# A fourth buffer of exponentials in the cross attention, value blocks moved between steps, and another order of items in the last stage

**Trace summary.** One profiled execution on the slowest core, in us unless ns is written; L12 is line 12 of the kernel. 1 busy time (PEld: TensorE's weight loads), 2 busy tenths in 40 slices (PEclk: granted clock), 3 DMA queues, 4 the chain that ended last, 5 costly groups with the idle time before them and its releaser, 6 DMA issues. The chain is left out here.

```text
span 358.2 us, 9016 instructions; the slowest of 8 cores (351.9 to 358.2 us)
## 1 busy us (share of the span) xinstructions
PE 300.6 (84%) x3004; PEld 141.3 (39%) x3004; DVE 221.5 (62%) x453; ACT 216.3 (60%) x358; POOL 80.0 (22%) x150
## 2 busy tenths in 40 slices
PE   7578888769988988999898988899997858878883
PEld 2237666433632332333333333234344324444341
DVE  0452956457898868888768986894327493228231
ACT  2066345156457767888786777877972452743854
POOL 5028217316510103010111161250002020203100
PEclk9678999789999999999999999999999695999997
DMA  5997312220122221000000000000000000000001
GB/s 151 316 320 251 91 53 110 102 103 13 30 76 104 107 108 42 2 3 2 2 0 3 3 3 0 2 3 3 2 0 2 1 2 0 3 0 3 3 0 32
DMA packets 6669, 18.34 MB, mean 51 GB/s; under 512 B 912, under 2 KB 2912, under 8 KB 6624
## 3 DMA queue, kind: packets, MB, share of 16 engines
q1 hardware_dynamic: 6128, 17.59, 14.6%
q10 hardware_dynamic: 496, 0.16, 0.2%
HBM read 15.84 MB, written 1.90 MB: 50 GB/s over the span
## 5 line engine op out<-in xcount | busy, mean ns | idle before, releaser
L1150 DVE TENSOR_REDUCE mpart<-slot 128x2 f32<-128x802 f32 x128 | 121.8, 990 | 23.8 <-PE slot L936 22.7
L1104 ACT ACTIVATE pT<-slot 128x1024 f32<-128x1024 f32 (+1 forms) x104 | 104.2, 1023 | 18.3 <-PE slot L948 17.3
L963 PE MATMUL acc<-pT,v 128*9 128x256 f32 (+1 forms) x832 | 64.2, 381 | 0.0
L936 PE MATMUL slot<-Kst,Qu 64*128 64x401 f16 x256 | 43.4, 336 | 8.5 <-ACT pT L1104 5.0
L948 PE MATMUL slot<-Qs,Kst 64*128 64x256 bf16 (+1 forms) x416 | 40.8, 273 | 3.3 <-DVE mpart L1150 2.6
L936 PEld LDWEIGHTS slot<-Kst,Qu 64*128 64x128 bf16 x256 | 14.0, 93 | 36.6 <-issue 34.6
L948 PEld LDWEIGHTS slot<-Qs,Kst 64*128 64x128 f16 (+1 forms) x416 | 14.3, 95 | 32.0 <-issue 29.5
L1745 DVE TENSOR_REDUCE c_nmax<-lring 128x2 f32<-128x256 f32 (+1 forms) x32 | 16.0, 549 | 11.2 <-PE lring L1456 11.1
L963 PEld LDWEIGHTS acc<-pT,v 128*9 128x9 f32 (+1 forms) x832 | 12.5, 88 | 22.3 <-issue 22.0
L1203 POOL TENSOR_TENSOR accS<-accS,rinv 128x256 f32<-128x256 f32 x8 | 5.8, 730 | 66.5 <-ACT rinv L1084 63.1
L483 DVE SCALAR_TENSOR_TENSOR vs<-pv,tscale,bvb 128x256 f32<-128x256 f32 x32 | 13.9, 476 | 9.1 <-PE pv L307 9.1
(11 more groups left out here) (350 smaller groups left out, 485.6 us busy)
## 6 DMA issues: line engine op xcount, KB each, us to landing
Kst<-kscr SPq DMA_DIRECT2D x32, 200.1 KB
xnat<-in_x_rows_dram SPq DMA_DIRECT2D x4, 512.0 KB, 11.8
xcols<-in_x_cols_dram SPq DMA_DIRECT2D x4, 512.0 KB, 14.2
ctxT<-in_ctx_cols_dram SPq DMA_DIRECT2D x2, 800.5 KB, 10.8
kscr<-khl SPq DMA_DIRECT2D x4, 400.2 KB
wt<-in_weights_dram SPq DMA_DIRECT2D x1, 576.0 KB, 15.3
cm<-in_const_mats_dram SPq DMA_DIRECT2D x1, 512.0 KB, 13.5
wp<-in_wp_dram SPq DMA_DIRECT2D x2, 256.0 KB, 9.6
```

What stands on the lines that cost most here:

```text
L936: ins = mm(slot("PAIR", n)[:, o, 0:UCOL], Qu[b][64 * o:64 * o + 64, 2 * q + i, P * half:P * half + P], keys.Kst[b][64 * o:64 * o + 64, 2 * ...
L963: ins = mm(acc[32 * i:32 * i + HD + 1, 0:L], keys.v9[b][0:r, kt, 4 * q + i, :], pT[s % PBUF][0:r, i % 2, L * (i // 2):L * (i // 2) + L], s ...
L1104: activation(pT[s % PBUF][0:r, :, :], slot("SCORES", s)[0:r, :, :], ACT.Exp).then_inc(exp_done, 1)
L1150: v.tensor_reduce(mpart[gr % 2][:, half, 2 * i:2 * i + 2, c], slot("PAIR", n)[:, :, 0:UCOL], AX.X, ALU.max)\
```

**Starting point.**

- median of 3 runs: 360.34 us (358.58 to 361.20)
- the profiled execution's own time: 359.75 us
- its span on the slowest core (core 4 of 8): 358.2 us (the eight: 351.9 to 358.2)
- mean granted TensorE clock, core 4: 0.941 of full speed
- busy over the span: PE 300.6 us (84%), DVE 221.5 (62%), ACT 216.3 (60%), POOL 80.0 (22%)
- exponentials `pT`, first to last start: 102.9 to 263.6 us
- last stage's first TensorE item: 271.6 us

**Reference program.**

```python
def _L0_xattn_ref(x_query, x_context, Wq, Wkv, Wp, bp, ln_g, ln_b):
    q = (x_query @ Wq).reshape(B, Nq, 16, 8).transpose(0, 2, 1, 3)
    kv = (x_context @ Wkv).reshape(B, Nc, 2, 16, 8)
    k, v = kv[:, :, 0].transpose(0, 2, 1, 3), kv[:, :, 1].transpose(0, 2, 1, 3)
    q, k = layernorm(q, ln_g, ln_b) * SCALE, layernorm(k, ln_g, ln_b)
    attn = softmax(einsum('bhqd,bhkd->bhqk', q, k))
    return einsum('bhqk,bhkd->bhqd', attn, v).transpose(0, 2, 1, 3).reshape(B, Nq, 128) @ Wp + bp

x = x + _L0_attn_ref(_layernorm(x), ...)
x = x + _L0_xattn_ref(_layernorm(x), ctx_1024, ...)
x = x + _L0_ffn_ref(_layernorm(x), w_gate, w_up, w_down)    # blocks of 16 rounded to FP4, gate/up/down
x = x + _L1_attn_ref(_layernorm(x), ...)                    # h = lam * h + (1 - lam) * x_t
x = x + _L1_xattn_ref(ctx_1024, ctx_1024, _layernorm(x), Wk, Wv, Wq, Wo)   # causal
x = x + _L1_ffn_ref(_layernorm(x), ...)                     # tanh of three products
```

**Change tried.** A fourth buffer `pT[3]` lies in the memory of `kU[0]` and `kU[1]`, which the keys' preparation has done with by then (a wait on its counter guards the first use). `PATTERN` gives step 7 of a group no values product and step 8 two, and moves one pair from step 10 to step 9; the values' index is now counted from the V's of the pattern. Two of the query transposes (`STACKS`) come a step earlier. Side items of row 0 in `BESIDE` and the items of the last stage stand in another order: of the last stage, a first CMAX pair of group 1 goes ahead of the quantisation, GATE and UP of both tiles follow each other, and single CDEN, CEXP, CSHIFT items move by some places. The work itself is the same.

```diff
--- before.py
+++ after.py
@@ -107,7 +107,8 @@
     def __init__(self, nc, g, ctx):
         sb = lambda n, s, d=F32: ctx.enter_context(nc.sbuf_tensor(n, s, d))
         self.nc, self.g = nc, g
-        self.kU, self.krs = ([sb(f"{t}{i}", [P, KCH]) for i in range(4)] for t in ("kU", "krs"))
+        self.shifted = sb("kU", [P, 4, KCH])
+        self.kU, self.krs = [self.shifted[:, i, :] for i in range(4)], [sb(f"krs{i}", [P, KCH]) for i in range(4)]
         self.ksq, self.kn = ([sb(f"{t}{i}", [P, KCH]) for i in range(2)] for t in ("ksq", "kn"))
         self.khl, self.flat, self.Kst, self.v9 = [], [], [], []
         self.add_batch(ctx)
@@ -709,11 +710,11 @@
 LAG = 3
 WARM = KT + LAG + 1
 VLAG = 2
-PATTERN = ("SPVX", "SPPVX", "SPVX", "SVX", "PSVPX", "SPVPX", "SPVX", "SVX", "PSPVX", "SPPVX", "SPVX", "SVXP", "SPVX")
+PATTERN = ("SPVX", "SPPVX", "SPVX", "SVX", "PSVPX", "SPVPX", "SPVX", "SX", "PSVPVX", "SPPVXP", "SVX", "SVXP", "SPVX")
 COPY = 2
 SHIFT_AT, DEN_AT, OUT_AT = 1, 3, 5
-STACKS = (46, 59, 61, 63)
-PBUF = VLAG + 1
+STACKS = (46, 58, 60, 63)
+PBUF = 4
 
 
 def pairs_of(step):
@@ -773,18 +774,19 @@
 
 TAIL = KT * GROUPS
 BESIDE = [
-    (73, ("KNAT", 0)), (74, ("XTOK", 0)), (75, ("XNORM", 0)), (76, ("XAPPLY", 0)), (79, ("XQUANT", (0, 0))),
-    (80, ("XQUANT", (0, 1))), (81, ("XQUANT", (0, 2))), (81, ("XQUANT", (0, 3))), (81, ("XQUANT", (0, 4))),
-    (83, ("XQUANT", (0, 5))), (83, ("XQUANT", (0, 6))), (84, ("XQUANT", (0, 7))), (84, ("XQUANT", (0, 8))),
-    (84, ("XQUANT", (0, 9))), (82, ("KREST", 0)), (86, ("KNAT", 1)), (88, ("XQT", 0)), (89, ("GATE", (0, 0))),
-    (90, ("GATE", (0, 1))), (91, ("UP", (0, 0))), (92, ("UP", (0, 1))), (92, ("SIGMOID", (0, 0))), (93, ("SIGMOID", (0, 1))),
-    (94, ("KREST", 1)), (96, ("HQUANT", (0, 0))), (98, ("HQUANT", (0, 1))), (99, ("HQUANT", (0, 2))), (99, ("HQUANT", (0, 3))),
-    (99, ("HQUANT", (0, 4))), (101, ("HQUANT", (0, 5))), (101, ("HQUANT", (0, 6))), (TAIL + 1, ("HQUANT", (0, 7))),
-    (TAIL + 1, ("HQUANT", (0, 8))), (TAIL + 1, ("HQUANT", (0, 9))), (TAIL - 1, ("CVAL", 0)), (TAIL, ("KSTACK", (0, 0))),
-    (TAIL + 1, ("KSTACK", (0, 1))), (TAIL + 3, ("HQT", (0, 0))), (TAIL + 3, ("HQT", (0, 1))), (TAIL + 3, ("HQT", (0, 2))),
-    (TAIL + 4, ("DOWN", 0)), (TAIL + 5, ("MEAN", (0, 0))), (TAIL + 7, ("VARIANCE", (0, 0))), (TAIL + 9, ("RIN", 0)),
-    (TAIL + 11, ("ROUT", 0)), (TAIL + 6, ("KSTACK", (1, 0))), (TAIL + 8, ("KSTACK", (1, 1))), (TAIL + 12, ("MEAN", (0, 1))),
-    (TAIL + 14, ("VARIANCE", (0, 1))), (TAIL + 16, ("QNATC", 0)), (TAIL + 18, ("QSTACKA", 0)), (TAIL + 18, ("QSTACKB", 0))]
+    (74, ("KNAT", 0)), (73, ("XTOK", 0)), (74, ("XNORM", 0)), (74, ("XAPPLY", 0)), (75, ("XQUANT", (0, 0))),
+    (76, ("XQUANT", (0, 1))), (78, ("XQUANT", (0, 2))), (79, ("XQUANT", (0, 3))), (79, ("XQUANT", (0, 4))),
+    (80, ("XQUANT", (0, 5))), (82, ("XQUANT", (0, 6))), (82, ("XQUANT", (0, 7))), (84, ("XQUANT", (0, 8))),
+    (86, ("XQUANT", (0, 9))), (89, ("KREST", 0)), (84, ("KNAT", 1)), (88, ("XQT", 0)), (89, ("GATE", (0, 0))),
+    (90, ("GATE", (0, 1))), (91, ("UP", (0, 0))), (94, ("UP", (0, 1))), (93, ("SIGMOID", (0, 0))), (95, ("SIGMOID", (0, 1))),
+    (101, ("KREST", 1)), (96, ("HQUANT", (0, 0))), (97, ("HQUANT", (0, 1))), (98, ("HQUANT", (0, 2))),
+    (99, ("HQUANT", (0, 3))), (100, ("HQUANT", (0, 4))), (100, ("HQUANT", (0, 5))), (101, ("HQUANT", (0, 6))),
+    (TAIL - 1, ("HQUANT", (0, 7))), (TAIL - 1, ("HQUANT", (0, 8))), (TAIL - 1, ("HQUANT", (0, 9))), (TAIL, ("CVAL", 0)),
+    (TAIL - 1, ("KSTACK", (0, 0))), (TAIL + 4, ("KSTACK", (0, 1))), (TAIL + 3, ("HQT", (0, 0))), (TAIL + 3, ("HQT", (0, 1))),
+    (TAIL + 3, ("HQT", (0, 2))), (TAIL + 4, ("DOWN", 0)), (TAIL + 5, ("MEAN", (0, 0))), (TAIL + 7, ("VARIANCE", (0, 0))),
+    (TAIL + 9, ("RIN", 0)), (TAIL + 11, ("ROUT", 0)), (TAIL + 5, ("KSTACK", (1, 0))), (TAIL + 8, ("KSTACK", (1, 1))),
+    (TAIL + 12, ("MEAN", (0, 1))), (TAIL + 13, ("VARIANCE", (0, 1))), (TAIL + 15, ("QNATC", 0)), (TAIL + 19, ("QSTACKA", 0)),
+    (TAIL + 19, ("QSTACKB", 0))]
 
 
 def late_in_cross():
@@ -806,7 +808,7 @@
         sb = lambda n, s, d=F32: ctx.enter_context(nc.sbuf_tensor(n, s, d))
         ps = lambda n, s, d=F32: ctx.enter_context(nc.psum_tensor(n, s, d))
         sem = lambda n: g.sem("x_" + n)
-        pT = [sb(f"pT{n}", [P, 2, KCH]) for n in range(PBUF)]
+        pT = [sb(f"pT{n}", [P, 2, KCH]) for n in range(3)] + [keys.shifted[:, 2 * n:2 * n + 2, :] for n in range(PBUF - 3)]
         mpart = [sb(f"mpart{n}", [P, 2, 4, 4]) for n in range(2)]
         emax, eres, zeros = sb("emax", [P, 2, 4]), sb("eres", [P, 2, 4]), sb("ezero", [P, 2, 4])
         accS, rinv = sb("accS", [P, 4, L]), sb("rinv", [P, L])
@@ -840,15 +842,19 @@
         def order(step):
 
             pairs = [("PAIR", n) for n in pairs_of(step)]
-            s, v = score_step(step), score_step(step - VLAG)
+            s = score_step(step)
+            group, j = divmod(step, KT)
+            v = KT * (group - 1) + sum(x.count("V") for x in PATTERN[0:j]) - LAG - VLAG
             out = []
-            for x in PATTERN[step % KT]:
+            for x in PATTERN[j]:
                 if x == "P" and pairs:
                     out.append(pairs.pop(0))
                 elif x == "S" and s >= 0:
                     out.append(("SCORES", s))
-                elif x == "V" and v >= 0:
-                    out.append(("VALUES", v))
+                elif x == "V":
+                    if 0 <= v < KT * GROUPS:
+                        out.append(("VALUES", v))
+                    v += 1
                 elif x == "X":
                     out += side.get(step, [])
             return out
@@ -1101,6 +1107,8 @@
                         r = rows(s % KT)
                         need(act, pv_mm, s - PBUF + 1)
                         act.wait_ge(score_mm, s + 1)
+                        if 3 <= s < PBUF:
+                            act.wait_ge(keys.k_split, 3 * (2 * s))
                         activation(pT[s % PBUF][0:r, :, :], slot("SCORES", s)[0:r, :, :], ACT.Exp).then_inc(exp_done, 1)
                     copy(step)
                     for kind, n in side.get(step - 1, []):
@@ -1257,27 +1265,26 @@
 
     half = lambda kind, n, q, j: [(kind, (n, q, j)), (kind, (n, q, j + 1))]
     return [
-        *half("CMAX", 0, 0, 0), ("XTOK", 1), ("XNORM", 1), *half("CMAX", 0, 0, 2), ("XAPPLY", 1), ("XQUANT", (1, 0)),
-        ("CVAL", 1), ("CSHIFT", (0, 0)), ("XQUANT", (1, 1)), ("XQUANT", (1, 2)), ("XQUANT", (1, 3)), ("XQUANT", (1, 4)),
-        ("XQUANT", (1, 5)), ("XQUANT", (1, 6)), *half("CEXP", 0, 0, 0), ("XQUANT", (1, 7)), ("XQUANT", (1, 8)),
-        *half("CEXP", 0, 0, 2), ("XQUANT", (1, 9)), ("XQT", 1), *half("CMAX", 0, 1, 0), ("GATE", (1, 0)),
-        *half("CMAX", 0, 1, 2), ("UP", (1, 0)), ("SIGMOID", (1, 0)), ("GATE", (1, 1)), *half("CMAX", 0, 2, 0), ("UP", (1, 1)),
-        ("SIGMOID", (1, 1)), ("HQUANT", (1, 0)), ("HQUANT", (1, 1)), ("CSHIFT", (0, 1)), ("HQUANT", (1, 2)),
-        ("HQUANT", (1, 3)), *half("CMAX", 0, 2, 2), ("HQUANT", (1, 4)), ("CVALUE", (0, 0)), *half("CEXP", 0, 1, 0),
-        *half("CEXP", 0, 1, 2), ("HQUANT", (1, 5)), ("HQUANT", (1, 6)), ("CSHIFT", (0, 2)), ("HQUANT", (1, 7)),
-        ("HQUANT", (1, 8)), ("HQUANT", (1, 9)), *half("CEXP", 0, 2, 0), *half("CMAX", 0, 3, 0), ("HQT", (1, 0)),
-        ("HQT", (1, 1)), ("HQT", (1, 2)), ("DOWN", 1), *half("CEXP", 0, 2, 2), *half("CMAX", 0, 3, 2), ("MEAN", (1, 0)),
-        ("CVALUE", (0, 1)), ("VARIANCE", (1, 0)), ("CSHIFT", (0, 3)), ("CDEN", (0, 0)), ("RIN", 1), ("CDEN", (0, 1)),
-        *half("CEXP", 0, 3, 0), *half("CEXP", 0, 3, 2), ("ROUT", 1), ("MEAN", (1, 1)), ("VARIANCE", (1, 1)),
-        ("CVALUE", (0, 2)), ("QNATC", 1), ("CVALUE", (0, 3)), ("QSTACKA", 1), ("QSTACKB", 1), ("CDEN", (0, 2)),
-        ("CDEN", (0, 3)), *half("CMAX", 1, 0, 0), *half("CMAX", 1, 0, 2), *half("CMAX", 1, 1, 0), *half("CMAX", 1, 1, 2),
-        ("COUT", 0), ("CSHIFT", (1, 0)), *half("CMAX", 1, 2, 0), *half("CMAX", 1, 2, 2), ("MEAN", (0, 2)),
-        *half("CMAX", 1, 3, 0), ("CSHIFT", (1, 1)), *half("CEXP", 1, 0, 0), *half("CEXP", 1, 0, 2), *half("CEXP", 1, 1, 0),
-        *half("CEXP", 1, 1, 2), *half("CMAX", 1, 3, 2), ("CSHIFT", (1, 2)), ("CVALUE", (1, 0)), *half("CEXP", 1, 2, 0),
-        *half("CEXP", 1, 2, 2), ("CSHIFT", (1, 3)), ("CDEN", (1, 0)), ("CVALUE", (1, 1)), *half("CEXP", 1, 3, 0),
-        *half("CEXP", 1, 3, 2), ("CDEN", (1, 1)), ("CVALUE", (1, 2)), ("CVALUE", (1, 3)), ("CDEN", (1, 2)), ("CDEN", (1, 3)),
-        ("COUT", 1), ("VARIANCE", (0, 2)), ("MEAN", (1, 2)), ("VARIANCE", (1, 2)), ("FINAL", 0), ("FINAL", 1), ("TOKENS", 0),
-        ("TOKENS", 1)]
+        *half("CMAX", 0, 0, 0), ("XTOK", 1), *half("CMAX", 0, 0, 2), ("XNORM", 1), ("XAPPLY", 1), *half("CMAX", 0, 1, 0),
+        ("XQUANT", (1, 0)), ("CVAL", 1), ("XQUANT", (1, 1)), ("XQUANT", (1, 2)), ("XQUANT", (1, 3)), ("CSHIFT", (0, 0)),
+        ("XQUANT", (1, 4)), ("XQUANT", (1, 5)), ("XQUANT", (1, 6)), *half("CEXP", 0, 0, 0), ("XQUANT", (1, 7)),
```

(17 more changed lines are left out.)

**After the run.** Run time went down by 2.8%.

The kernel after takes 350.01 us (median of 4 runs, 349.10 to 354.92). Its ratio to the kernel before is 0.972, 95% interval 0.967 to 0.976. The profiled execution took 349.10 us, its slowest core 347.6 us.

The account below looks back on a forecast made before the run. It took TensorE as the fullest engine of the cross attention, whose 161 us could shrink only by its idle 9%, about 15 us. Sum: 360.3 - 2 (waits) - 1 (last stage) = 357.4 us, range 353.5 to 362.0.

Parts of the forecast that it names:

- The 2 us: Cross attention: the new pattern takes about 2 us, a fifth, off 11.8 us of TensorE's named waits.
- the 1 us: Last stage, row 1's feed-forward: about 1 us net from GATE and UP one after another.
- The early pair of score maxima: Last stage: the early CMAX pair fills part of TensorE's 1.53 us wait for the shift's split.
- GATE and UP in a row: Row 1's feed-forward: 1.5 to 2 us off GATE to hidden, quantisation delayed 0.76 us by VectorE's reduction.
- The fourth buffer alone: Cross attention: removes nothing, as no ScalarE wait is seen to end on the values' product; only permits the new pattern.
- The other side it named: Step 8: ScalarE short of scores, 0.6 us in each of 8 groups, 365 us; slower by over 1% given 0.14.

Follow-up runs that it names:

- the new first third of the order: Kernel before with only the first 37 items of the last stage's list in the new order (early CMAX pair, GATE and UP in a row): 357.92 us, ratio 0.993.

**Why the prediction was wrong.**

The prediction was a small gain, 360.3 - 2 - 1 = 357.4 us with a range down to 353.5, and the kernel took 350.0 us. The 2 us were for the cross attention, which with the stretch behind it gave 3.3; the 1 us was for the last stage, which gave 5.7.

**The main cause of the result is TensorE's clock in the last stage.** The change shortened that stage from 85.6 to 79.9 us (medians of the eight cores), more than half of the whole gain. Before, the cores spent 10.2 to 17.1 us of it at 1.2 GHz in place of 2.4; after, 0 to 13.7 us, with 3.4 in the median. The new order of the stage, alone in the kernel before, gave this gain: 80.2 us (cores 4 to 7) and 0.982 of the time. Windows from the stage's start, core 3, before and after (us, busy us of PE, PEld, DVE, ACT, POOL, then the granted clock):

```profile
265.00:285.00 20.00, 16.05 (x106) 7.36 (x106) 13.79 (x48) 8.16 (x20) 2.72 (x9) 0.83 0.00 1
285.00:305.00 20.00, 14.73 (x86) 7.73 (x83) 9.26 (x24) 8.72 (x22) 2.22 (x9) 0.74 0.00 1
```

```profile
264.00:284.00 20.00, 14.24 (x113) 6.98 (x114) 16.33 (x56) 10.12 (x24) 3.64 (x13) 1.00 0.00 1
284.00:304.00 20.00, 15.68 (x117) 8.20 (x117) 7.80 (x19) 10.76 (x28) 3.58 (x6) 1.00 0.01 1
```

After, TensorE ran 230 products in these 40 us, before 192, in nearly the same busy time (29.9 and 30.8 us). Its busy share says nothing of this; the column with 0.83 and 0.74 against 1.00 does. That it is mostly the clock, and not a shorter chain of items, was shown by leaving the order alone: the kernel before with 22 more idle-filling products (their results are not used) in the gaps, and every useful item in its old place, spent 80.9 us in the stage and ran at 0.983 of the time before. Its core at full clock, core 4:

```profile
266.00:286.00 20.00, 16.45 (x123) 7.83 (x124) 15.93 (x54) 9.03 (x22) 2.72 (x9) 1.00 0.00 1
286.00:306.00 20.00, 16.88 (x125) 8.83 (x124) 8.31 (x20) 11.93 (x30) 3.65 (x10) 1.00 0.01 1
```

That core took 79.6 us in the old order, the two of the kernel after that kept full clock 79.1 and 79.9. The old order showed it without added products, too. In the kernels with only the pattern or only the side items moved, 3 of 16 cores missed the first fall of the clock and had one of 6.8 us, about 20 us into the stage: they took 81.3, 81.4 and 81.9 us, while the kernel before took 83.7 to 86.6. Two cores with the new order and three buffers had a like stretch from 19 us and took 80.6 us each. So the order in itself is worth between nothing and 1.3 us, and the clock the rest, 4.4 to 5.7 us.

Equal time at half clock is no fair comparison: with 10.2 us of it the old order took 83.7 and the new 81.4 us, with 13.7 us 85.0 to 85.5 and 82.6. But the old order had its first fall 6.5 to 9.5 us into the stage and the new one none before 16 us. Falls at like places leave the 0.7 to 1.3 us above.

The gains of the three parts run alone add up: 1.003 for buffer and pattern, 0.988 for the side items and 0.982 for the last stage's order make 0.973 together, and the kernel after has 0.972.

Step by step:

- **The early pair of score maxima would fill part of TensorE's 1.53 us wait for the shift.** Right as an event: the wait fell to 0.55 us. Its effect was left out: the sum gave it nothing beyond the 1 us, but all eight cores of the kernel before fell to half clock 6.5 to 9.5 us into the stage, 1 to 4 us behind this gap. In the four kernels that had the new first third of the order no core of 32 fell before 16 us into the stage. With six more idle-filling products ahead of the shift the wait was 0.24 us, and no core of eight fell before 37 us. For TensorE the new list differs up to there only by the place of that pair and of the one behind it. The pair was not moved by itself.
- **GATE and UP in a row would save 1.5 to 2 us and the earlier reduction cost 0.76: 1 us net for the last stage.** This is the failed term of the sum: the stage gave 5.7 us, and what the term left out is the clock. The quantisation did end later, by 0.4 us (8.7 against 8.2 us into the stage), and GATE's exponential came 2.0 us earlier (10.9 against 12.9). But with more idle-filling products in the old order it came at 11.0 us too, as on the three cores of the old order without the first fall. The prediction read ScalarE's 3.38 us of idle time ahead of it as an effect of the order. It fell to 1.22 us, but in the old order at full clock it was 1.75 us too, so the clock made 1.6 us of it: four idle-filling products took 1.89 us where they take 1.04 at full clock, and GATE 1.38 where it takes 0.76. The trace before had the row with those 1.89 us, and these windows of core 4, with a granted clock of 0.78 and 0.84. The sum used neither.

```profile
270.00:285.00 15.00, 11.50 (x65) 5.14 (x64) 8.80 (x35) 4.28 (x12) 1.55 (x5) 0.78 0.00 1
285.00:300.00 15.00, 10.45 (x79) 4.96 (x75) 12.27 (x32) 7.59 (x18) 2.49 (x8) 0.84 0.00 1
```

- **About 2 us would come off the cross attention, by the new pattern, out of 11.8 us of TensorE's waits ahead of the pair products and the scores.** The size was close (2.7 us, and 0.6 more behind it; the waits fell by 1.5), but that is partly luck, for the cause was wrong. The buffer and the pattern alone made these waits longer, 12.4 us, and the cross attention too, 161.7 to 163.1 us (162.2 on the one core that kept full clock), with the kernel at 1.003 of the time. The side items of row 0, which the prediction gave no term, did it: moved alone, they shortened the cross attention by 2.0 us and the stretch behind it by 0.6, at 0.988 of the time, with the waits at 11.5 us. The pattern adds 0.7 us to that.
- **The fourth buffer alone would remove nothing and only permit the pattern.** The first half was not run by itself; it rests on the trace before, where no wait ends on the values product. The second half holds in part: the new pattern runs with three buffers too, but the kernel after then has 3.8 us of waits on the values product and a cross attention 1.1 us longer.
- **The other side it named, two values products ahead of the next scores that leave ScalarE short, at 4.8 us.** A loss shows only where the pattern stands alone, at 0.5 us at full clock. The clock can add to it: of the 24 cores in the three kernels with the new pattern, 11 had a fall of 3.4 us in the cross attention, between 194 and 203 us, and none of the 40 cores in the five kernels with the old pattern.

The Trainium skill's page "TensorE: Matmul & The Clock Gate", section "A second HAM failure mode: psum-queue depth-cycling", tells of a kernel in which frequent short idle times between groups of products make TensorE's clock swing between its two levels, at a cost in throughput. The traces agree: the longest wait near the first fall is only 1.53 us, and the clock that the change kept is worth 4.4 to 5.7 us of the last stage.

**What to carry to other kernels.**

Before pricing a new order of a latency-bound stage, read the granted clock of that stage in every core's trace. Where it is under 1.00, many of its products stand in the rows at half speed, and the waits for them too long, and an item that fills a gap can be worth more than the gap: here the first third of the new order took 1.0 us off one wait of TensorE, and an exponential 7 us later came 2.0 us earlier. The cheapest test is to keep the order and fill the gaps ahead of TensorE's waits with spare products: here that gave 1.7% without moving an item. And when a change has several parts, give each its own term: the part with the long description (the buffer and the pattern) was worth 0.7 us beside the others and cost time alone, while the moved side items were worth 2.6.

**What the runs showed of the hardware.**

- The length of the last stage follows its time at half clock. In the kernel before, the core with 10.2 us of it took 83.7 us, those with 13.7 us 85.0 to 85.5, those with 17.1 us 85.7 to 86.6; with the clock kept by added products it was 79.6. That is about 0.4 us lost for each us at half clock, in a stage where TensorE waits much of the time. The place counts as well: in the new order a fall of 6.8 us that began 16 us into the stage left it at 79.4 to 80.0 us, one that began at 19 us at 80.6.
- Falls of the clock differ between the cores of one execution, though all run the same program: after the change two cores had none in the stage, and one had 13.7 us. They account for most of the spread of that stage, 79.1 to 82.6 us.
- Even the cross attention, where TensorE is busy nine tenths of the time, can lose its clock: in the kernel after one core of eight spent 3.4 us at half clock, from 196.6 to 200.0 us, and took 160.4 us in place of 159.0.
- The page of TensorE's clock in the Trainium skill, "TensorE: Matmul & The Clock Gate", section "What's actually happening", gives two levels, 1.2 and 2.4 GHz. All traces here show these two and no third, on all 8 cores.
